# Inverse square roots of three norms as exp(-0.5 ln v) on ScalarE

## The edit

The Newton rounds on VectorE (`rsqrt`), the additions of epsilon and the copies around them go: 13 instructions of each 64-channel norm, one more of the first (a mark that released the load of the text), and 12 of the offset norm, 39 in all in a body. ScalarE gets two activations for each norm, Ln and then Exp with scale -0.5, at the start of slots 0, 1 and 2, ahead of the other work that its program has there. VectorE waits for their result where the rounds stood. ScalarE loads the table set by name once at its start. The load of the text waits for `norm_ready` in place of the mark.

```diff
+            def rstd_offset(b):
+                act.wait_ge(offset_step, b * OFFSET_STEPS + 6)
+                nc.scalar.activation(lnv[:, 0:TILES], s8d[:], ACT.Ln, bias=eps[:, 0:1], scale=1.0 / OFFCH).then_inc(off_log, 1)
+                act.wait_ge(off_log, b + 1)
+                nc.scalar.activation(s8c[:], lnv[:, 0:TILES], ACT.Exp, scale=-0.5).then_inc(off_rstd, 1)
+
+            def rstd_norm(s, k):
+                act.wait_ge((stat1_done, stat2_done)[k], 2 * (s + 1) * TOKT)
+                nc.scalar.activation(lnv[:], (mv1, mv2)[k][:, :, 1], ACT.Ln, bias=eps[:, 0:1]).then_inc((log1_done, log2_done)[k], 1)
+                act.wait_ge((log1_done, log2_done)[k], s + 1)
+                nc.scalar.activation(rstd[k][:], lnv[:], ACT.Exp, scale=-0.5).then_inc((rstd1_ready, rstd2_ready)[k], 1)
...
                 if t == 0:
+                    if E:
+                        rstd_norm(f, 1)
                     if R:
                         expert_relus(g, 2, 0, (0, 1))
                 if t == 1:
+                    if M:
+                        rstd_norm(s, 0)
                     if E:
                         move_x3(f, 0)
...
+                if t == 2:
+                    if nxt:
+                        rstd_offset(b + 1)
...
             def start():
+                nc.scalar.preload_act_table_set("natural_log_exp_and_others")
                 queries_out(0, 0)
+                rstd_offset(0)
...
-            def rsqrt(step, semaphore, y, u, v):
-                # shift, subtract from the magic number, then three rounds of three instructions
...
                 chain(V.tensor_reduce(s8d[:], o2[:], AX.X, ALU.add))
                 yield
                 dve.wait_ge(offset_step, step.count())
-                chain(V.tensor_scalar(s8a[:], s8d[:], 1.0 / OFFCH, EPS, ALU.mult, ALU.add))
-                yield
-                yield from rsqrt(step, offset_step, s8c[:], s8d[:], s8a[:])
+                dve.wait_ge(off_rstd, b + 1)
                 dve.wait_ge(offset_step, step.count())
                 chain(V.tensor_tensor(o1[:], o1[:], s8c[:].unsqueeze(2).to_broadcast(hidden_shape), ALU.mult))
...
             def norm_scale(s, k, mv):
-                step = Steps(s * NORM_STEPS, 13 * k)
-                dve.wait_ge((stat1_done, stat2_done)[k], 2 * (s + 1) * TOKT)
-                V.tensor_scalar(ve[:], mv[:, :, 1], EPS, None, ALU.add).then_inc(norm_step, 1)
...
-                yield from rsqrt(step, norm_step, y0[:], ny[:], ve[:])
-                dve.wait_ge(norm_step, step.count())
-                V.tensor_copy(rstd[k][:], y0[:]).then_inc(norm_step, 1)
-                step.next()
-                yield
-                V.scalar_tensor_tensor(nmr[k][:], mv[:, :, 0], -1.0, y0[:], ALU.mult, ALU.mult).then_inc(norm_ready, 1)
+                dve.wait_ge((rstd1_ready, rstd2_ready)[k], s + 1)
+                V.scalar_tensor_tensor(nmr[k][:], mv[:, :, 0], -1.0, rstd[k][:], ALU.mult, ALU.mult).then_inc(norm_ready, 1)
...
-                     [some(norm, 10)] * nxt,
+                     [some(norm, 6)] * nxt,
```

More of the change, by code:

```diff
@@ L116, in active @@
     return not isinstance(b, int) or 0 <= b - LAG[stage] < BATCH
-OFFSET_STEPS = 33
-NORM_STEPS = 26
+OFFSET_STEPS = 21
 ROUTE_STEPS = 19
@@ L212, in build @@
         mv2 = sb("mv2", [P, TOKT, 2])
[L213 to L216, removed]
+        eps = sb("eps", [P, 1])
+        lnv = sb("lnv", [P, TOKT])
         rstd = [sb(f"rstd{k}", [P, TOKT]) for k in range(2)]
@@ L286, in build @@
         stat2_done = sem("stat2_done")
-        var_ready = sem("var_ready")
+        off_log = sem("off_log")
+        log1_done = sem("log1_done")
+        log2_done = sem("log2_done")
+        off_rstd = sem("off_rstd")
+        rstd1_ready = sem("rstd1_ready")
+        rstd2_ready = sem("rstd2_ready")
         x1_ready = sem("x1_ready")
@@ L293, in build @@
         x2_ready = sem("x2_ready")
-        norm_step = sem("norm_step")
         norm_ready = sem("norm_ready")
@@ L352, in load_text @@
                 if not (isinstance(b, int) and b == 0):
-                    sp.wait_ge(var_ready, b)
+                    sp.wait_ge(norm_ready, 2 * b - 1)
                 sp.dma_start(H[par][0:TXT, TILES, :], txt[bass.ds(b, 1)].rearrange("o p c -> (o p) c")).then_inc(txt_in, 16)
@@ L404, in _ @@
             nc.gpsimd.memset(batch_row[:], 0.0).then_inc(cleared, 1)
+            nc.gpsimd.memset(eps[:], EPS).then_inc(cleared, 1)
             def start():
@@ L427, in _ @@
             pe.wait_ge(sampling_consts_in, 16 * len(SAMPLING_CONSTS))
-            pe.wait_ge(cleared, 8)
+            pe.wait_ge(cleared, 9)
             def queries(b, half):
@@ L738, in _ @@
             act.wait_ge(sampling_consts_in, 16 * len(SAMPLING_CONSTS))
-            act.wait_ge(cleared, 8)
+            act.wait_ge(cleared, 9)
             def queries_out(b, par):
@@ L927, in _ @@
             dve.wait_ge(sampling_consts_in, 16 * len(SAMPLING_CONSTS))
-            dve.wait_ge(cleared, 8)
+            dve.wait_ge(cleared, 9)
             V = nc.vector
             V.tensor_scalar(bo2[:], bo2[:], OFFSET_SCALE, None, ALU.mult).then_inc(cleared, 1)
-            dve.wait_ge(cleared, 9)
+            dve.wait_ge(cleared, 10)
             V.tensor_tensor(ref_pix[:], ref_pix[:], bo2[:].unsqueeze(1).to_broadcast([P, TILES, OFFSETS]),
                             ALU.add).then_inc(cleared, 1)
-            dve.wait_ge(cleared, 10)
+            dve.wait_ge(cleared, 11)
             hidden_shape = [P, TILES, OFFCH]
@@ L951, in next @@
                     self.n += 1
-            def rsqrt(step, semaphore, y, u, v):
-                I32 = mybir.dt.int32
-                dve.wait_ge(semaphore, step.count())
-                V.tensor_scalar(u.bitcast(I32), v.bitcast(I32), 1, None, ALU.logical_shift_right).then_inc(semaphore, 1)
-                step.next()
-                yield
-                dve.wait_ge(semaphore, step.count())
-                V.tensor_scalar(y.bitcast(I32), u.bitcast(I32), -1.0, float(0x5F375A00), ALU.mult, ALU.add).then_inc(semaphore, 1)
-                step.next()
-                yield
[L964 to L976, removed]
             def weight_corners(b, half):
@@ L1034, in offset_norm @@
                 V.tensor_tensor(o2[:], o2[:], o1[:], ALU.mult).then_inc(gelu_arg, 1)
-                assert step.n == 23
+                assert step.n == 11
                 yield
@@ L1042, in offset_gelu @@
                 yield
-                dve.wait_ge(offset_step, b * OFFSET_STEPS + 24)
+                dve.wait_ge(offset_step, b * OFFSET_STEPS + 12)
                 V.reciprocal(o3[:], o3[:]).then_inc(offset_step, 1)
                 yield
-                dve.wait_ge(offset_step, b * OFFSET_STEPS + 25)
+                dve.wait_ge(offset_step, b * OFFSET_STEPS + 13)
                 V.tensor_tensor(o4[:], o1[:], o3[:], ALU.mult).then_inc(off_h, 1)
@@ L1050, in positions @@
             def positions(b, par):
-                step = Steps(b * OFFSET_STEPS, 25)
+                step = Steps(b * OFFSET_STEPS, 13)
                 def chain(ins):
@@ L1191, in norm_scale @@
             def norm_scale(s, k, mv):
-                step = Steps(s * NORM_STEPS, 13 * k)
-                dve.wait_ge((stat1_done, stat2_done)[k], 2 * (s + 1) * TOKT)
-                V.tensor_scalar(ve[:], mv[:, :, 1], EPS, None, ALU.add).then_inc(norm_step, 1)
-                step.next()
-                if k == 0:
-                    dve.wait_ge(norm_step, step.count())
-                    V.tensor_copy(mark[:], ve[:, 0:1]).then_inc(var_ready, 1)
-                yield
-                yield from rsqrt(step, norm_step, y0[:], ny[:], ve[:])
-                dve.wait_ge(norm_step, step.count())
-                V.tensor_copy(rstd[k][:], y0[:]).then_inc(norm_step, 1)
-                step.next()
-                yield
-                V.scalar_tensor_tensor(nmr[k][:], mv[:, :, 0], -1.0, y0[:], ALU.mult, ALU.mult).then_inc(norm_ready, 1)
+                dve.wait_ge((rstd1_ready, rstd2_ready)[k], s + 1)
+                V.scalar_tensor_tensor(nmr[k][:], mv[:, :, 0], -1.0, rstd[k][:], ALU.mult, ALU.mult).then_inc(norm_ready, 1)
                 yield
```

## The computation

```python
def layer_norm(x, g, b, eps=1e-05):
    mu, var = jnp.mean(x, -1, keepdims=True), jnp.var(x, -1, keepdims=True)
    return (x - mu) * jax.lax.rsqrt(var + eps) * g + b

def tok(x):                                   # 1024 queries an image, 8 samples each
    q_feat = bilinear_sample(x, ref_points)
    h = gelu(layer_norm(q_feat @ W_o1 + b_o1, ln_g, ln_b))
    points = ref + (h @ W_o2 + b_o2) * 4.0 * scale
    sampled = bilinear_sample(x, points)      # gathered rows
    ...                                       # keys, values, softmax over 8 samples

h = concatenate([tok(x), txt], axis=1)        # 1101 tokens, 64 channels
h = h + lds(_layernorm(h))                    # state scan with 256 states, 10 taps
h = h + moe(_layernorm(h))                    # 6 experts, top 2
```

## Baseline

| what | value |
|---|---|
| time, median of 3 runs | 1633.73 us (1630.78 to 1636.91) |
| profiled execution, its own time | 1630.18 us |
| its span, mean granted clock | 1627.6 us, 0.956 of full |
| PE busy | 1347.8 us (83%) |
| DVE busy | 1364.2 us (84%), 4210 instructions |
| ACT busy | 717.4 us (44%), 1937 instructions |
| POOL busy | 1064.6 us (65%) |
| chain that ended last | PE 32%, DVE 26%, issue 20%, POOL 17%, ACT 2% |

### Its profile

How to read it: one execution, slowest core, us unless ns; L and a number is a source line. 1 busy time by engine, 2 the same in 40 slices (tenths; PEclk the granted TensorE clock), 3 DMA queues, 4 the chain that set the end, 5 groups by cost and what they waited for, 6 DMA issues and landing times.

```text
span 1627.6 us, 29257 instructions
## 1 busy us (share of the span) xinstructions
PE 1347.8 (83%) x8672; PEld 1078.7 (66%) x8672; DVE 1364.2 (84%) x4210; ACT 717.4 (44%) x1937; POOL 1064.6 (65%) x1036
## 2 busy tenths in 40 slices
PE   2345577998989888989889888998889898999897
PEld 1335476867767676867668666876668586867564
DVE  2587898989999988999899988999899999998422
ACT  0213334464545435454445535454454645463532
POOL 2777777777767776677757677576757777672000
PEclk9966788999999989999999999999999999999999
DMA  4333434333333333243333334233333433331000
GB/s 132 108 115 97 126 97 126 97 109 119 103 120 107 119 103 115 82 121 105 106 102 105 118 103 130 70 106 116 104 107 102 124 97 109 88 105 36 6 6 9
DMA packets 75343, 160.78 MB, mean 99 GB/s; under 512 B 38688, under 2 KB 40224, under 8 KB 72992
## 3 DMA queue, kind: packets, MB, share of 16 engines
q0 software_dynamic: 49152, 134.28, 28.3%
q1 hardware_dynamic: 26016, 24.39, 4.9%
HBM read 154.09 MB, written 4.51 MB: 97 GB/s over the span
## 4 chain that ended last, share of the span: by engine, by line
PE 32%; DVE 26%; issue 20%; POOL 17%; ACT 2%; DVEq 1%; DMA 1%; SPq 0%; POOLq 0%; ACTq 0%
POOL G L417 17%; PE kv L475 6%; PE ring L600 6%; DVE G L1099 5%; PE pA L443 3%; DVE g L1114 3%; PE pB L530 3%; PE ring L575 3%; PE ring L579 2%; PE ring L588 2%; DVE av L1148 2%; PE ring L602 2%; DVE prodv L1141 1%; DVE states L1219 1%; DVE scores L1127 1%
## 5 line engine op out<-in xcount | busy, mean ns | idle before, releaser
L417 POOL DMA_INDIRECT G<-in_fm_rows,idx x1024 | 1057.3, 1033 | 411.2 <-issue 307.7
L475 PE MATMUL kv<-wkv,sT 128*128 128x128 f32 x2048 | 294.8, 304 | 162.5 <-DVE prodv L1141 154.3
L475 PEld LDWEIGHTS kv<-wkv,sT 128*128 128x128 f32 x2048 | 272.0, 214 | 197.9 <-DVE prodv L1141 103.9
L1099 DVE TENSOR_TENSOR G<-G,w 128x512 f32<-128x512 f32 x432 | 292.2, 682 | 34.5 <-DMA G<-in_fm_rows,idx 34.4
L823 ACT ACTIVATE a<-ring,b 128x384 f32<-128x384 f32 x288 | 166.6, 580 | 182.4 <-PE ring L579 117.0
L769 ACT ACTIVATE G<-G,w 128x64 f32<-128x64 f32 x640 | 161.0, 335 | 178.3 <-DMA G<-in_fm_rows,idx 178.3
L760 ACT ACTIVATE sT<-tbank 128x512 f32<-128x512 f32 x256 | 137.0, 586 | 112.2 <-PE tbank L464 112.0
L1114 DVE TENSOR_TENSOR g<-G 128x512 f32<-128x512 f32 x256 | 173.9, 682 | 0.4 <-ACT G L769 0.4
L575 PE MATMUL ring<-X,w 128*128 128x384 f32 x288 | 125.0, 543 | 36.2 <-DVE a L1324 12.8
L464 PE MATMUL tbank<-ident,g 128*128 128x128 f32 x1024 | 137.4, 278 | 18.1 <-DVE g L1114 18.0
L464 PEld LDWEIGHTS tbank<-ident,g 128*128 128x128 f32 x1024 | 120.8, 146 | 33.9 <-DVE g L1114 20.7
(11 more groups left out here) (134 smaller groups left out, 2080.7 us busy)
## 6 DMA issues: line engine op xcount, KB each, us to landing
qc<-in_qcorn SPq DMA_DIRECT2D x16, 1024.0 KB, 5.6
G<-in_fm_rows,idx POOLq DMA_INDIRECT x1024
out<-fin SPq DMA_DIRECT2D x32, 96.0 KB
corner_w<-in_wtab SPq DMA_DIRECT2D x1, 1024.0 KB, 7.0
out<-fin SPq DMA_DIRECT2D x16, 64.0 KB
w<-in_w_in SPq DMA_DIRECT2D x2, 192.0 KB, 2.5
H<-in_txt SPq DMA_DIRECT2D x16, 19.2 KB
out<-fin SPq DMA_DIRECT2D x16, 19.2 KB
```

Of the source, the lines that this page charges most:

```text
L417: nc.gpsimd.indirect_dma_start(out=G[:, t, k * 4 * CH:(k + 1) * 4 * CH], out_offset=None, in_=fm_rows, in_offset=bass.IndirectOffsetOnAxis ...
L475: mm = nc.tensor.matmul(kv[:, k, :], sT[t % 2][:, k, :], wkv[:], start=True, stop=True)
L1099: V.tensor_tensor(view, view, w4[par][:, t, 4 * k:4 * (k + PIECE)].unsqueeze(2).to_broadcast([P, 4 * PIECE, CH]), ALU.mult).then_inc(g_wei ...
```

## Timing with the edit

Slower: a run takes 7.9% more time than it did.

The changed kernel takes 1765.07 us (median of four runs, 1760.41 to 1765.37) against 1634.70 us of the kernel before (1630.78 to 1636.91): 1.079 times, 95% interval 1.0765 to 1.0816, or 130 us more.

What follows compares the result with a forecast made beforehand. DVE and PE were taken as both nearly full, waiting in turn. About 8 us of waits against 4 to 5 saved, part absorbed, gave 1.8 us a body, about 29 us over 16 bodies: 1662 us, range 1595 to 1710.

Steps and rivals of the forecast that it cites:

- The mechanism: Slots 0, 1 and 2: DVE wants each result early, while ACT's pair stands behind a copy that PE delivers late.
- the sum of cost and gain: Per body: about 8 us of waits against 4 to 5 us saved, part absorbed, leaving 1.8 us longer.
- new waits of DVE: DVE waiting for ACT: nearly 2 us in slot 0, nearly 4 in slot 1, 2 to 3 in slot 2, about 8.
- worth of the removed work: 39 small DVE instructions a body, at 0.1 to 0.13 us each, would save 4 to 5 us a body.
- absorbed by old waits: Part of the 3 to 4 us left falls into existing waits between PE and DVE, leaving 1.8 us a body.
- The activations as such: ACT's own six added activations a body were expected to matter little, ACT being half idle.
- The strongest way to the other side: DVE's delay uses up later waits for PE; nearly 4 us a body stays saved, about 1575 us; chance of faster 0.27.

## Review

### Why the prediction was wrong in size and right in direction

The forecast was slower, 1662 us in a range up to 1710; the kernel took 1765.07. (A body is the work on one image, near 92 us before, and has eight slots, one for each tile of queries. DVE is VectorE, ACT ScalarE, PE TensorE.)

**The mechanism was right and is the main cause.** ACT works its program in order, and the change put each Ln and Exp pair behind a copy of transposed samples and what stands ahead of it, in slots 1 and 2 work that waits for TensorE, while DVE wanted the result at the head of the slot. DVE stood still in these waits for 171 us of the execution. With the same work, and the three results taken later in VectorE's slots, the kernel took 1601.18 us and these waits 0.7 us: 164 us are theirs. With VectorE's program left alone and only the pairs moved forward in ScalarE's it took 1624.07 us, against 1632.21 of the kernel before on that chip. The Trainium skill, "PSUM — Partial Sum Buffer", section "Engine vs sequencer instructions", says that the queues of ScalarE and VectorE are strict FIFO; the traces agree, a pair whose input was there at 954.7 began at 959.90, after all that stood ahead of it.

**The step that failed is the sum of cost and gain.** The prediction took 8 us a body of waits, less 4 to 5 us of saved work, less a part that falls into waits that PE and DVE already have for each other, and came to 1.8 us a body. Measured were 8.1 us a body (130.4 us over 16). All three terms were off, each to the same side:

| term, us a body (of 16) | predicted | measured | from |
|---|---|---|---|
| new waits of DVE | 8 | 10.7 | 171.4 us in the trace |
| worth of the removed work | 4 to 5 | 1.8 | 28.7 us: 1629.84 before, 1601.18 with the results taken later |
| absorbed by old waits | 1.7 | 0.5 | 171.4 us of waits, 163.9 us of time |
| longer by | 1.8 | 8.4 | directly compared: 8.1 |

No single term carries the miss. Without any absorption the prediction's own figures give 3.5 us a body, about 1690 us.

**The waits were undersized.** In the full bodies they were 11.7 us, in the body shown nearly 2 us forecast and 1.88 measured in slot 0, nearly 4 and 5.19 in slot 1, 2 to 3 and 4.64 in slot 2. Two causes show in the traces. For slot 2 the forecast gave no time for the copy: before the change it ran from 899.38 to 900.46, and with the pair of half a microsecond behind it and the result wanted at 897 that alone gives 4 us. In slot 1 it read the copy at its old time, 3.07 us after the start of the slot, but the copy now began after 4.30 us. Its transposes stand in PE's program behind an expert matmul that waits for the second of two products that DVE makes of an expert's units (`a`), and this product stood behind the new wait of slot 0: it began 3.70 us after the start of the slot in place of 1.70, and PE stood 2.20 us for it in place of 0.21. One wait made the next one longer.

**The removed work was worth less.** The removed instructions held DVE alone for 3.6 us a body (57.8 us in all), 0.09 us each where the forecast took 0.10 to 0.13, and even without any wait only 1.8 us of it came out in the time; waits for PE, the gathers and ACT grew by 37 us.

**The absorption came and was paid back.** It was there for the two 64-channel norms: 105 us of their waits were worth 64 us of time (1765.07 against 1700.92 with those two taken late), and DVE's wait for PE at the experts' last addition was 30.8 us with them and 62.2 without. The offset norm had nothing to fall into. The copy ahead of its pair comes 7.5 us after DVE's own product of the slot before, in either kernel, so DVE stood for 4.64 us, and PE then for 5.36 us, waiting for DVE's next product. That wait of 66.5 us was worth 92 us (1765.07 against 1672.64 with its result alone taken late).

**The half clock was not in the sum.** After its gap in slot 2 PE did the next 16 projections in 3.78 us instead of 2.05, in each of eleven full bodies (at a granted clock of 0.50 in the one read), and DVE waited behind them, 4.40 us in the mean where it had waited 2.16. With only the offset norm's result taken late the projections were back at 2.00 to 2.05 us and PE's busy time 24.5 us lower. The wait cost 26 us more than its length. (With the norms' results taken late in both runs it is 29.8 us of PE's busy time and 37 us of time.) No run changes the clock alone, so this share is worked out from the traces. The kernel before with only the waits put in had 169.8 us of them and took 170 us longer (1800.32 against 1629.84). The two figures agree because two effects cancel there: PE's busy time grew by 46.5 us, while other waits of DVE shrank by 30 us.

**The activations as such were rightly left out.** Added to the kernel before with nobody waiting, the six gave 1628.28 against 1629.84 us. The table set was loaded once, in 1.3 us, as before.

**The strongest way to the other side**, the stall hidden in later waits for PE and about 1575 us, did not happen: 36 to 41 us of the two norms' waits were hidden, but the offset norm's cost 26 to 37 us more than its length. Even the kernel without the waits did not come to 1575.

The sum, from the runs: the waits cost 164 us (1765 less 1601), the removed work gives 29 back (1630 less 1601), together 135; the direct comparison says 130. The kernel before took 1629.84 to 1634.70 us in the different sets of runs, which is as much as the two sums differ by.

### What to carry to other kernels

Before moving a small step to an idle engine, find in its program what stands ahead of the new place and when that ends, and in the consumer's program how much work lies between the input and the use. Put the producer where its input is just ready, ahead of anything that waits for a third engine, or take the result some microseconds later; here either turned 1.079 times into 0.995 or 0.982 times with the same work. When two engines are both nearly full and take turns, do not count on old waits to absorb a new one: here two waits cost 0.6 to 0.7 of their length mostly because an existing wait gave way, and one cost 1.4 to 1.6 of it, where TensorE stood behind it and then ran at half clock. And count small instructions that are removed at less than they held their engine, here at half.

### What the runs showed of the hardware

An activation of 128x9 with a bias from SBUF (Ln) took 300 ns and one without (Exp) 211 ns. The Trainium skill, "ScalarE: Activation LUTs", section "What ACT_TABLE_LOAD costs", gives about 280 ns with such a bias and 186 ns without, each plus 0.833 ns for each element of a row, which would be estimates of 287 and 194 ns; the trace is a little above both. Ln, Exp, Copy, Identity and Relu ran from one table set with one load of 1283 ns in the whole execution.

A small instruction of VectorE (128x8 or 128x9) lasts about 0.16 us, holds the engine for 0.09 us (57.8 us for 624) and was worth 0.05 us of time here (28.7 us).

Gaps of 5.29 to 5.36 us on TensorE were followed by 16 projections in 3.78 us, against 2.05 at full rate, in each of the eleven bodies 3 to 13 of the changed kernel; in the one read the granted clock was 0.50, the level of 1.2 GHz. After gaps of about 2 us both happened: in slot 1 of the changed kernel the same group took 2.05 us, the full rate, in ten of eleven bodies and 3.12 in one, and in slot 3 of the kernel before it took 3.31 to 3.68 us in four of eleven, in one of them after a gap of 1.94 us with a granted clock of 0.53 behind it. So the length of the gap alone does not tell the clock after it.
